# Edges dealt to partitions in runs of four, and selection matmuls of 128 rows, in a graph attention kernel

## The chip, the cores and the metric

One Trainium2 chip, one core of it. The metric is the device time of one execution in microseconds (us), as the median of several runs. The kernel is written by engine: PE (matmuls), DVE (vector), ACT (scalar and activation), POOL (general, and the issuer of gathers and scatters) and SP (the issuer of plain DMAs) each have their own program, and they wait for each other by semaphores.

## The reference

50,000 nodes of 256 features, 50,000 edges sorted by destination, 64 attributes an edge. Cut to the part around the change:

```python
xn = layernorm(x)
m = xn @ W_n2m.T                             # 128 wide
q, k, v = m @ Wq.T + bq, m @ Wk.T + bk, m @ Wv.T + bv     # 4 heads of 32
e = (edge_attr @ W_edge.T) @ We.T            # per edge
alpha = sum(q[dst] * (k[src] + e), per head) * scale
alpha = softmax of alpha over the edges of one dst
out = segment_sum((v[src] + e) * alpha, dst) # per node
out = gate(out, m @ Wskip.T + bskip) @ W_m2n.T
x = x + out + linear_attention(xn)
x = x + layernorm(x) @ W_ffn.T + b
```

## The kernel before

Seven stages run one after the other (`STAGES`): setup, project, attend, softmax, readout, aggregate, combine. Each sweeps over 98 units (`NU`) of 512 nodes or 512 edges (`U = T * P`, with `T = 4` tiles of `P = 128` partitions; the last unit overlaps the one before it). In a sweep every engine's body takes unit j, and works on older units for the later steps of the pipeline (`st.back(n)`); buffers rotate by `st.slot(n)`. Between the stages data go through tables in DRAM.

- setup loads the weights and the edge lists, turns the indices of source, destination and target row into columns (PE, line 438, then DVE, line 397), and fills `sel_w` and `sel_m`, the matrices of 0 and 1 used in aggregate. They have `WR = 13` rows.
- project makes k, v, q and skip of all nodes (`kvqs_tab`).
- attend: POOL gathers k and v of the source and q of the destination for every edge, four gathers of 128 edges each (lines 738 and 744), while SP loads the edge attributes (`at_ea`, line 700), stores v + e (`vj_tab`, line 716) and the raw scores (`score_tab`). Edge t*128 + p of a unit lies in partition p, tile t. Beside this, in the same sweep, the sums of the linear attention are made.
- softmax: all scores come back at once, one unit a partition, 4 heads x 512 edges along the row. Because edges are sorted by destination, maximum and sum per destination are scans along the row on DVE (lines 988, 1014). Weights go out as `wgt_tab`: per unit 12 rows (three bf16 parts of 4 heads) and one row that says whether an edge has the destination of the one before.
- aggregate, per unit: SP loads `vj` (line 1154) and `wg`, 13 x 512 bf16 (line 1159). PE turns vj into columns (four transposes to `psV`, line 1185), turns the running sums of the unit three before back into rows (four transposes to `psR`, line 1192), and spreads the weights over 128 partitions with two matmuls of 13 rows and 512 columns, `psW` with `sel_w` (line 1197) and `psG` with `sel_m` (line 1198), in this order. ACT copies psV to `vT` (line 1208) and psR to `rows` (line 1213). DVE scans the unit before (line 1238: run = psG * run + msg, along the 512 edges) and then multiplies msg = vT * psW (line 1244). SP stores `rows` to `run_tab` (line 1172). POOL scatters one of four tiles of positions a unit (line 225).
- combine gathers each node's last running sum from `run_tab` and finishes all the rest, in halves of units.

Buffers of the aggregate loop that bound how far an engine runs ahead: vj, wg, run and rows four each, vT, msg, psV, psW, psG and psR two each.

Of the kernel before, what the change touches and what calls it, by code (L numbers as in the profile page):

```python
# [32 lines left out]
BF16 = mybir.dt.bfloat16  # L33
# [5 lines left out]
P = 128  # L39
N, D = 50000, 256  # L40
E, R = 50000, 64
C, H = 128, 4
# [4 lines left out]
T = 4  # L47
U = T * P
NU = -(-N // U)
# [5 lines left out]
WR = 3 * H + 1  # L55
# [175 lines left out]
def setup(nc, A, K):  # L231

    with ExitStack() as ctx:
# [25 lines left out]
        keep = t.sb("keep", [NU, U])  # L259
        no_edge = t.sb("no_edge", [POS_ROWS, N // POS_ROWS], I32)  # L260
        zero_row = t.sb("zero_row", [1, C])
        sel_w = t.sb("sel_w_f", [WR, C])
        sel_m = t.sb("sel_m_f", [WR, C])
        psA = t.psum("setup_psA", [P, 512])
        psB = t.psum("setup_psB", [P, 512])
        psC = t.psum("setup_psC", [P, 512])
# [47 lines left out]
        with nc.Block() as block:  # L314
# [117 lines left out]
            @block.tensor  # L432
            def _(pe):
                pe.wait_ge(const_done, 1)
                pe.wait_ge(rows_ready, 1)
                for f, ps in ((src_f[:], psE), (dst_f[:, 1:U + 1], psF), (row_f[:], psG)):
                    for n in range(T):
                        mm = nc.tensor.transpose(ps[:, n * NU:(n + 1) * NU], f[:, n * P:(n + 1) * P],
                                                 K.ident[0:NU, 0:NU])
                    mm.then_inc(cols_turned, 1)  # L440
                pe.wait_ge(weights_in, 16 * len(loads))
                nc.tensor.transpose(psD[0:R, 0:C], we_nat[:], K.ident[:]).then_inc(weights_turned, 1)
                for n in range(4):
                    mm = nc.tensor.transpose(psA[:, n * P:(n + 1) * P], kvqs_nat[:, n, :], K.ident[:])
                mm.then_inc(weights_turned, 1)
                for c in range(DC):
                    nc.tensor.transpose(psB[:, c * P:(c + 1) * P], n2m_nat[:, c * P:(c + 1) * P], K.ident[:])
                for c in range(DC):
                    mm = nc.tensor.transpose(psB[:, (DC + c) * P:(DC + c + 1) * P], m2n_nat[:, c, :], K.ident[:])
                mm.then_inc(weights_turned, 1)  # L450
                for i in range(DC):
                    for o in range(DC):
                        mm = nc.tensor.transpose(psC[:, i * D + o * P:i * D + (o + 1) * P],
                                                 ffn_nat[:, o, i * P:(i + 1) * P], K.ident[:])
                mm.then_inc(weights_turned, 1)
                pe.wait_ge(weT_ready, 1)

                nc.tensor.matmul(psH[0:R, 0:C], wedge_nat[:], weT[:], start=True, stop=True).then_inc(edgeT_ready, 1)
# [195 lines left out]
def attend(nc, A, K):  # L654

    with ExitStack() as ctx:
# [33 lines left out]
            "at_prod_done", "at_sc_done", "at_scT_done", "at_scT_copied")  # L690

        def edge_tiles(dram, st):
            return unit_rows(dram, st).rearrange("(t p) d -> p t d", p=P)

        with nc.Block() as block:
            @block.sync
# [237 lines left out]
def softmax(nc, A, K):  # L934
# [3 lines left out]

    with ExitStack() as ctx:
        t = Tools(nc, ctx)  # L940
        score = t.sb("sm_score", [NU, H, U])
        fwd = t.sb("sm_fwd", [NU, H, U])
        whole = t.sb("sm_whole", [NU, H, U])
# [7 lines left out]
        psX = t.psum("sm_psX", [P, P])  # L951
        psY = t.psum("sm_psY", [P, P])
        psZ = t.psum("sm_psZ", [P, P])
        score_in, wgt_out, vec, hand_ready, turned, carry_ready, turned_back, shifted, prob_ready, wgt_ready = t.sems(
            "sm_score_in", "sm_wgt_out", "sm_vec", "sm_hand_ready", "sm_turned", "sm_carry_ready",
            "sm_turned_back", "sm_shifted", "sm_prob_ready", "sm_wgt_ready")
        BEFORE = U - DUP

# [3 lines left out]
        with nc.Block() as block:  # L962
            @block.sync
            def _(sp):
                sp.dma_start(score[:].rearrange("u h e -> u (h e)"),
                             K.score_tab.rearrange("(u r) e -> u (r e)", r=H * T)).then_inc(score_in, 16)
                sp.wait_ge(wgt_ready, 1)
                sp.dma_start(K.wgt_tab.rearrange("(u r) e -> u (r e)", r=WR),
                             wgt[:].rearrange("u h e -> u (h e)")).then_inc(wgt_out, 16)
                sp.wait_ge(wgt_out, 16)  # L970

            @block.vector
            def _(dve):
# [42 lines left out]
                    chained(ins)  # L1016

                dve.wait_ge(score_in, 16)
                scan_units(0, *scans[0], score, fwd)
                scan_units(1, *scans[1], fwd, whole)  # L1020
                nc.vector.tensor_tensor(score[:], score[:], whole[:], ALU.subtract).then_inc(shifted, 1)
# [12 lines left out]

            @block.scalar
            def _(act):
                act.wait_ge(shifted, 1)
                nc.scalar.activation(prob[:].rearrange("u h e -> u (h e)"), score[:].rearrange("u h e -> u (h e)"),
                                     ACT.Exp, scale=SCALE).then_inc(prob_ready, 1)
# [87 lines left out]
def aggregate(nc, A, K):  # L1127


    with ExitStack() as ctx:  # L1130
        t = Tools(nc, ctx)
        vj = [t.sb(f"ag_vj{s}", [P, T, C]) for s in range(4)]
        wg = [t.sb(f"ag_wg{s}", [WR, U], BF16) for s in range(4)]
        vT = [t.sb(f"ag_vT{s}", [P, U]) for s in range(2)]
        msg = [t.sb(f"ag_msg{s}", [P, U]) for s in range(2)]
        run = [t.sb(f"ag_run{s}", [P, U]) for s in range(4)]
# [7 lines left out]
        v_turned, v_copied, w_spread, msg_done, run_done, run_turned, rows_done, pos_done = t.sems(  # L1144
            "ag_v_turned", "ag_v_copied", "ag_w_spread", "ag_msg_done", "ag_run_done", "ag_run_turned",
            "ag_rows_done", "ag_pos_done")
        pos_out = K.aggregate_pos_out

        with nc.Block() as block:
            @block.sync  # L1150
            def _(sp):
                def load(st):
                    st.wait_free(sp, v_turned, slots=4)
                    sp.dma_start(vj[st.slot(4)][:], unit_rows(K.vj_tab, st).rearrange("(t p) d -> p t d", p=P)
                                 ).then_inc(vj_in[st.slot(4)], 16)
                    st.wait_free(sp, w_spread, slots=4)
                    frm = (K.wgt_tab[st.j * WR:(st.j + 1) * WR, :] if st.static else
                           K.wgt_tab[bass.ds(st.j * WR, WR), :])
                    sp.dma_start(wg[st.slot(4)][:], frm).then_inc(wg_in[st.slot(4)], 16)

                def body(st):
                    if st.static and st.j == 0:
                        load(st)
                        load(st.ahead(1))
                    if st.ahead(2).valid():
                        load(st.ahead(2))
                    done = st.back(4)
                    if done.valid():
                        done.wait(sp, rows_done)
                        if done.last():  # L1170
                            done.back(1).wait_dma(sp, rows_out)
                        sp.dma_start(unit_rows(K.run_tab, done).rearrange("(t p) d -> p t d", p=P),
                                     rows[done.slot(4)][:]).then_inc(rows_out[done.slot(4)], 16)
                sweep(sp, NU, 4, 4, body, cycle=4, reach=2)
                for s in range(4):
                    sp.wait_ge(rows_out[s], 16 * len(range(s, NU, 4)))

            @block.tensor
            def _(pe):
                def body(st):  # L1180
                    if st.valid():
                        st.wait_dma(pe, vj_in)
                        st.wait_free(pe, v_copied)
                        for n in range(T):
                            mm = nc.tensor.transpose(psV[st.s][:, n * P:(n + 1) * P], vj[st.slot(4)][:, n, :], K.ident[:])
                        mm.then_inc(v_turned, 1)
                    late = st.back(3)
                    if late.valid():
                        late.wait(pe, run_done)
                        late.wait_free(pe, rows_done)  # L1190
                        for n in range(T):
                            mm = nc.tensor.transpose(psR[late.s][:, n, :], run[late.slot(4)][:, n * P:(n + 1) * P], K.ident[:])
                        mm.then_inc(run_turned, 1)
                    if st.valid():
                        st.wait_dma(pe, wg_in)
                        st.wait_free(pe, run_done)
                        nc.tensor.matmul(psW[st.s][:], K.sel_w[:], wg[st.slot(4)][:], start=True, stop=True)
                        nc.tensor.matmul(psG[st.s][:], K.sel_m[:], wg[st.slot(4)][:], start=True, stop=True
                                         ).then_inc(w_spread, 1)
                sweep(pe, NU, 4, 3, body, cycle=4)  # L1200

            @block.scalar
            def _(act):
                def body(st):
                    if st.valid():
                        st.wait(act, v_turned)
                        st.wait_free(act, msg_done)
                        nc.scalar.copy(vT[st.s][:], psV[st.s][:]).then_inc(v_copied, 1)
                    late = st.back(3)
                    if late.valid():  # L1210
                        late.wait(act, run_turned)
# [34 lines left out]

            @block.gpsimd
            def _(pool):
                def body(st):
                    st.wait(pool, pos_done)  # L1250
                    if st.last():
# [366 lines left out]
class Kept:  # L1618


    def __init__(self, nc, ctx, out):
# [18 lines left out]
        self.neg_half = t.sb("neg_half", [P, T])  # L1640
        self.minus_one = t.sb("minus_one", [P, 1])
        self.head_mask = t.sb("head_mask", [P, P])
        self.sel_w = t.sb("sel_w", [WR, C], BF16)
        self.sel_m = t.sb("sel_m", [WR, C], BF16)
        self.not_done = t.sb("not_done", [P, 1])
        self.last_unit = t.sb("last_unit", [P, 2])
        self.mixv, self.mixo = [t.sb(n, [P, DC, D]) for n in ("mixv", "mixo")]
# [64 lines left out]
```

## Time and profile before

| | us |
|---|---|
| median of 3 runs | 3721.34 (3698.66 to 3721.58) |
| the profiled execution | 3717.35 |
| its span, first to last instruction | 3715.6 |
| setup, until the first load of project | 48 |
| project | 48 to 745 |
| attend | 745 to 1759 |
| softmax and readout | 1760 to 1863 |
| aggregate | 1863 to 2153 |
| combine | 2154 to 3716 |

Over the span PE is busy 87%, DVE 78%, POOL 72%, ACT 54%. The mean granted clock of PE is 0.930 of full speed; it has two levels, 1.2 GHz (shown as 0.50) and 2.4 GHz (1.00). These shares are means over stages with different limits, so each stage is read by itself. In a timeline, a row has start, duration, engine, line, operation, output <- inputs, and, in brackets, how long the engine stood idle before and what ended that. Matmul durations include the pipeline, so the distance from start to start tells what a step costs.

### The profile page before, as it was taken

To read this page: it belongs to the slowest core of one execution; us is meant where nothing else is said; L and a number is where in the kernel's file an instruction comes from. 1 tells how busy PE (TensorE), PEld (TensorE's weight loads), DVE (VectorE), ACT (ScalarE), POOL (GpSimd) and SP (SyncE) were. 2 spreads that over 40 slices of the span, in tenths; PEclk is the share of its full clock that TensorE was granted. 3 is DMA by queue.
4 is the path that set the end of the run, shared out by engine and by line. 5 is a ranking of instruction groups with operands and counts; after the bars stand their busy time and mean duration, and the time that the engine had idled before them with its cause. 6 is when DMAs were issued, how large, how long until landed. Compare 5 with 4: busy or idle time off the path is not lost. (4 is left out here: it accounts for less than half of the span.)

```text
span 3715.6 us, 84077 instructions
## 1 busy us (share of the span) xinstructions
PE 3248.4 (87%) x20933; PEld 2755.7 (74%) x20933; DVE 2893.8 (78%) x7476; ACT 1996.9 (54%) x4420; POOL 2664.4 (72%) x3464
## 2 busy tenths in 40 slices
PE   3877889888989999898099979999999999999998
PEld 2544556677878888787055568998999889999998
DVE  4666677777778777786867768888888888888887
ACT  2444455533333333332034467777777777777776
POOL 4655567677777777776033368888888888888886
PEclk8999999989999999999555589999999999999999
DMA  4999999965555555554079933333333333333332
GB/s 128 211 207 199 210 242 255 245 194 165 168 167 169 166 167 166 167 166 126 14 170 186 190 107 101 100 100 99 102 102 102 101 101 101 100 99 101 102 102 69
DMA packets 440153, 535.66 MB, mean 144 GB/s; under 512 B 119685, under 2 KB 326813, under 8 KB 427361
## 3 DMA queue, kind: packets, MB, share of 16 engines
q1 hardware_dynamic: 383652, 432.00, 43.7%
q0 software_dynamic: 56448, 103.06, 11.1%
q8 instruction: 20, 0.33, 0.0%
q14 instruction: 33, 0.26, 0.0%
HBM read 326.83 MB, written 208.03 MB: 144 GB/s over the span
## 5 line engine op out<-in xcount | busy, mean ns | idle before, releaser
L1344 POOL DMA_INDIRECT cb_ax<-run_tab,cb_last_edge x392 | 432.1, 1102 | 110.0 <-issue 90.1
L738 POOL DMA_INDIRECT at_kv<-kvqs_tab,at_idx x392 | 391.0, 997 | 120.1 <-issue 119.1
L744 POOL DMA_INDIRECT at_qd<-kvqs_tab,at_idx x392 | 373.3, 952 | 119.4 <-issue 118.5
L920 ACT ACTIVATE at_ex<-at_z,minus_one 128x512 f32<-128x512 f32 x196 | 141.7, 723 | 568.9 <-DVE at_z L779 568.9
L1605 ACT ACTIVATE cb_xm<-cb_x,cb_sh,cb_rs 128x256 f32<-128x256 f32 x392 | 214.7, 595 | 323.4 <-POOL cb_rs L1362 281.6
L551 DVE TENSOR_TENSOR pj_pr<-pj_psP,b_kvqs 128x512 f32<-128x512 f32 x392 | 243.3, 683 | 176.0 <-DMA kvqs_tab<-pj_pr 174.8
L889 PE MATMUL at_acc<-at_xn,at_phi 128*128 128x257 f32 x1568 | 374.9, 382 | 0.0
L225 POOL DMA_INDIRECT pos_tab<-pj_pos x294 | 299.6, 1019 | 83.3 <-issue 75.7
L179 PE MATMUL at_psK<-mixk_high,at_xnT_low 128*128 128x256 f32 x784 | 248.5, 317 | 84.3 <-DVE at_z L779 84.1
L628 ACT ACTIVATE pj_xn<-pj_x,pj_mr 128x256 f32<-128x256 f32 x392 | 214.2, 595 | 194.5 <-DVE pj_mr L557 193.8
L889 PEld LDWEIGHTS at_acc<-at_xn,at_phi 128*128 128x128 f32 x1568 | 286.4, 192 | 33.9 <-issue 0.4
L225 POOL DMA_INDIRECT pos_tab<-ag_pos x98 | 95.1, 971 | 297.7 <-DVE ag_pos L1220 292.6
L1427 DVE TENSOR_TENSOR cb_xnT_low<-cb_psT,cb_xnT_high 128x512 fp32r<-128x512 f32 x196 | 135.6, 692 | 174.8 <-ACT cb_xnT_high L1575 173.4
L1371 POOL TENSOR_TENSOR cb_qnT_low<-cb_qnF,cb_qnT_high 128x512 fp32r<-128x512 f32 x196 | 253.5, 1293 | 11.7 <-ACT cb_qnT_high L1593 4.0
L179 PEld LDWEIGHTS at_psK<-mixk_high,at_xnT_low 128*128 128x128 f32 x784 | 151.9, 194 | 123.2 <-DVE at_z L779 110.0
L179 PE MATMUL pj_psP<-kvqsT_high,pj_mT_low 128*128 128x512 f32 x392 | 187.2, 477 | 46.3 <-DVE pj_pr L551 46.2
L181 PE MATMUL at_psK<-mixk_high,at_xnT_high 128*128 128x256 f32 x784 | 225.4, 287 | 0.0
L180 PE MATMUL at_psK<-mixk_low,at_xnT_high 128*128 128x256 f32 x784 | 225.2, 287 | 0.0
L179 PE MATMUL cb_psQ<-mixq_high,cb_xnT_low 128*128 128x256 f32 x784 | 221.8, 283 | 0.0
L180 PE MATMUL cb_psQ<-mixq_low,cb_xnT_high 128*128 128x256 f32 x784 | 221.7, 283 | 0.0
L181 PE MATMUL cb_psQ<-mixq_high,cb_xnT_high 128*128 128x256 f32 x784 | 221.6, 283 | 0.0
L181 PE MATMUL cb_psY<-ffnT_high,cb_xmT_high 128*128 128x256 f32 x784 | 220.6, 281 | 0.0
(264 smaller groups left out, 11906.4 us busy)
## 6 DMA issues: line engine op xcount, KB each, us to landing
kvqs_tab<-pj_pr SPq DMA_DIRECT2D x98, 1024.0 KB
pj_x<-in_x_dram SPq DMA_DIRECT2D x98, 512.0 KB, 10.4
at_x<-in_x_dram SPq DMA_DIRECT2D x98, 512.0 KB, 4.3
cb_x<-in_x_dram SPq DMA_DIRECT2D x196, 256.0 KB, 2.8
out_dram<-cb_y SPq DMA_DIRECT2D x196, 256.0 KB, 2.0
vj_tab<-at_vj SPq DMA_DIRECT2D x98, 256.0 KB, 2.6
ag_vj<-vj_tab SPq DMA_DIRECT2D x98, 256.0 KB, 5.7
run_tab<-ag_rows SPq DMA_DIRECT2D x98, 256.0 KB, 5.8
```

Of the source, the lines that this page charges most:

```text
L179: nc.tensor.matmul(out, lhs.low[cols], rhs.high[row], start=start, stop=False)
L180: nc.tensor.matmul(out, lhs.high[cols], rhs.low[row], start=False, stop=False)
L181: return nc.tensor.matmul(out, lhs.high[cols], rhs.high[row], start=False, stop=stop)
L225: nc.gpsimd.indirect_dma_start(out=K.pos_tab[:, :], out_offset=bass.IndirectOffsetOnAxis(ap=pos[:, n:n + 1], axis=0), in_=pos[:, T + n:T + ...
L551: nc.vector.tensor_tensor(pr[done.s][:, n, :], psP[n][:], K.b_kvqs[:], ALU.add).then_inc(p_added, 1)
L628: nc.scalar.activation(xn[st.s][:, n, :], xt[st.slot(4)][:, n, :], ACT.Identity, scale=mr[st.s][:, n, 0:1], bias=mr[st.s][:, n, 1:2]).then ...
L738: nc.gpsimd.indirect_dma_start(out=kv[st.slot(6)][:, n, :], out_offset=None, in_=K.kvqs_tab.rearrange("n (a c) -> (n a) c", a=2), in_offse ...
L744: nc.gpsimd.indirect_dma_start(out=qd[st.slot(6)][:, n, :], out_offset=None, in_=K.kvqs_tab.rearrange("n (a c) -> (n a) c", a=4), in_offse ...
L889: mm = nc.tensor.matmul(acc[c][:], phi[late.s][:, n, c * P:(c + 1) * P], xn[late.slot(6)][:, n, :], start=first, stop=late.last() and n == ...
L1344: nc.gpsimd.indirect_dma_start(out=ax[st.slot(8)][:, n, 0, :], out_offset=None, in_=K.run_tab[:, :], in_offset=bass.IndirectOffsetOnAxis(a ...
L1371: nc.gpsimd.tensor_tensor(qnT[b.s].low[:], qnF[b.s][:], qnT[b.s].high[:], ALU.subtract).then_inc(S["Nl"], 1)
L1605: nc.scalar.activation(xm[d.s][:, n, :], x1[d.slot(4)][:, n, :], ACT.Identity, scale=rs[d.s][:, n:n + 1], bias=sh[d.s][:, n:n + 1]).then_i ...
```

## The change

The edges of a unit are dealt differently: edge p*4 + t lies in partition p, tile t, so that a partition's four rows are one run in DRAM. That holds for the loads of edge attributes, the store and load of `vj_tab` and the store of `run_tab`. So that the scans still go in the order of edges, the source and destination columns are turned with a step of four (PE, setup), the scores are put in order by four copies ahead of the first scan (two on DVE, two on ACT), ACT writes vT with a step of four elements, and PE reads run with a step of four for psR. Target rows and positions keep their order. Apart from that, `sel_w`, `sel_m` and the tiles of `wg` get 128 rows in place of 13; the added ones are zero: those of `wg` are cleared by POOL once, at the start of aggregate, and SP waits for that before its first load. The load of `wg` itself stays 13 rows.

```diff
 setup:
-        sel_w = t.sb("sel_w_f", [WR, C])
-        sel_m = t.sb("sel_m_f", [WR, C])
+        sel_w = t.sb("sel_w_f", [P, C])
+        sel_m = t.sb("sel_m_f", [P, C])
...
-                for f, ps in ((src_f[:], psE), (dst_f[:, 1:U + 1], psF), (row_f[:], psG)):
+                for f, ps, along in ((src_f[:], psE, "u (p t) -> u t p"), (dst_f[:, 1:U + 1], psF, "u (p t) -> u t p"),
+                                     (row_f[:], psG, "u (t p) -> u t p")):
                     for n in range(T):
-                        mm = nc.tensor.transpose(ps[:, n * NU:(n + 1) * NU], f[:, n * P:(n + 1) * P],
+                        mm = nc.tensor.transpose(ps[:, n * NU:(n + 1) * NU], f.rearrange(along, t=T)[:, n, :],
                                                  K.ident[0:NU, 0:NU])
 attend:
-            return unit_rows(dram, st).rearrange("(t p) d -> p t d", p=P)
+            return unit_rows(dram, st).rearrange("(p t) d -> p t d", t=T)
 softmax:
+        raw = t.sb("sm_raw", [NU, H, U])
...
-                sp.dma_start(score[:].rearrange("u h e -> u (h e)"),
+                sp.dma_start(raw[:].rearrange("u h e -> u (h e)"),
...
                 dve.wait_ge(score_in, 16)
+                for h in range(0, H, 2):
+                    nc.vector.tensor_copy(score[:, h, :].rearrange("u (p t) -> u t p", t=T),
+                                          raw[:, h, :].rearrange("u (t p) -> u t p", t=T)).then_inc(score_set, 1)
+                dve.wait_ge(score_set, H)
                 scan_units(0, *scans[0], score, fwd)
...
+                act.wait_ge(score_in, 16)
+                for h in range(1, H, 2):
+                    nc.scalar.copy(score[:, h, :].rearrange("u (p t) -> u t p", t=T),
+                                   raw[:, h, :].rearrange("u (t p) -> u t p", t=T)).then_inc(score_set, 1)
 aggregate:
-        wg = [t.sb(f"ag_wg{s}", [WR, U], BF16) for s in range(4)]
+        wg = [t.sb(f"ag_wg{s}", [P, U], BF16) for s in range(4)]
...
+                sp.wait_ge(wg_zero, 4)
...
-                    sp.dma_start(vj[st.slot(4)][:], unit_rows(K.vj_tab, st).rearrange("(t p) d -> p t d", p=P)
+                    sp.dma_start(vj[st.slot(4)][:], unit_rows(K.vj_tab, st).rearrange("(p t) d -> p t d", t=T)
...
-                    sp.dma_start(wg[st.slot(4)][:], frm).then_inc(wg_in[st.slot(4)], 16)
+                    sp.dma_start(wg[st.slot(4)][0:WR, :], frm).then_inc(wg_in[st.slot(4)], 16)
...
-                        sp.dma_start(unit_rows(K.run_tab, done).rearrange("(t p) d -> p t d", p=P),
+                        sp.dma_start(unit_rows(K.run_tab, done).rearrange("(p t) d -> p t d", t=T),
...
-                            mm = nc.tensor.transpose(psR[late.s][:, n, :], run[late.slot(4)][:, n * P:(n + 1) * P], K.ident[:])
+                            mm = nc.tensor.transpose(psR[late.s][:, n, :], run[late.slot(4)][:].rearrange("c (p t) -> c t p", t=T)[:, n, :],
+                                                     K.ident[:])
...
-                        nc.scalar.copy(vT[st.s][:], psV[st.s][:]).then_inc(v_copied, 1)
+                        nc.scalar.copy(vT[st.s][:].rearrange("c (p t) -> c t p", t=T),
+                                       psV[st.s][:].rearrange("c (t p) -> c t p", t=T)).then_inc(v_copied, 1)
...
             def _(pool):
+                for s in range(4):
+                    nc.gpsimd.memset(wg[s][:], 0.0).then_inc(wg_zero, 1)
 Kept:
-        self.sel_w = t.sb("sel_w", [WR, C], BF16)
-        self.sel_m = t.sb("sel_m", [WR, C], BF16)
+        self.sel_w = t.sb("sel_w", [P, C], BF16)
+        self.sel_m = t.sb("sel_m", [P, C], BF16)
```

## Rows read from the trace of the kernel before

**Rows 1.** The page's 40 slices of the span: PE busy, and its granted clock, in tenths.
```profile
PE   3877889888989999898099979999999999999998
PEclk8999999989999999999555589999999999999999
```

**Rows 2.** Busy times of a stretch of the aggregate stage, with the columns' names.
```profile
core 0: us, PE busy (x) PEld busy (x) DVE busy (x) ACT busy (x) POOL busy (x), PEclk, DMA share, GB/s
1950.00:2000.00 50.00, 48.63 (x171) 28.59 (x170) 34.44 (x52) 19.93 (x34) 16.49 (x17) 0.50 0.94 186
```

**Rows 3.** Waits, 1863 to 2153 us: who <- for whom: us in total, times, longest.
```profile
DVE ag_msg L1244 <- PE ag_psG L1198: 78.5, 96, 5.0
...
PE ag_psV L1185 <- DMA ag_vj<-vj_tab: 6.5, 2, 5.2
```

**Rows 4.** Timeline of one step in the loop of the aggregate stage.
```profile
1991.16 1.11 PE L1185 MATMUL ag_psV<-ident,ag_vj 128*128 128x128 f32 x4
1991.32 0.69 DVE L1244 TENSOR_TENSOR ag_msg<-ag_vT,ag_psW 128x512 f32<-128x512 f32 x1 [0.85 <-PE ag_psG L1198]
...
1992.07 1.06 PE L1192 MATMUL ag_psR<-ident,ag_run 128*128 128x128 f32 x4
1992.13 1.28 DVE L1238 TENSOR_TENSOR_SCAN ag_run<-ag_psG,ag_run,ag_msg 128x512 f32<-128x512 f32 x1
1992.38 0.59 ACT L1208 COPY ag_vT<-ag_psV 128x512 f32<-128x512 f32 x1 [1.42 <-PE ag_psV L1185]
...
1993.06 0.60 PE L1197 MATMUL ag_psW<-ag_wg,sel_w 13*128 13x512 bf16 x1
...
1993.46 0.63 PE L1198 MATMUL ag_psG<-ag_wg,sel_m 13*128 13x512 bf16 x1
...
1994.02 1.11 PE L1185 MATMUL ag_psV<-ident,ag_vj 128*128 128x128 f32 x4
```

**Rows 5.** Timeline, DVE in the first steps of the aggregate stage.
```profile
1870.52 0.69 DVE L1244 TENSOR_TENSOR ag_msg<-ag_vT,ag_psW 128x512 f32<-128x512 f32 x1
...
1871.24 1.28 DVE L1238 TENSOR_TENSOR_SCAN ag_run<-ag_psG,ag_run,ag_msg 128x512 f32<-128x512 f32 x1
...
1872.50 0.69 DVE L1244 TENSOR_TENSOR ag_msg<-ag_vT,ag_psW 128x512 f32<-128x512 f32 x1
```

**Rows 6.** Timeline, PE at the end of the aggregate stage.
```profile
2145.69 1.97 PE L1192 MATMUL ag_psR<-ident,ag_run 128*128 128x128 f32 x8
2147.91 1.11 PE L1192 MATMUL ag_psR<-ident,ag_run 128*128 128x128 f32 x4 [0.26 <-DVE ag_run L1238]
```

**Rows 7.** Busy times of two half microseconds there, columns as in rows 2.
```profile
2148.50:2149.00 0.50, 0.50 (x3) 0.12 (x1) 0.00 (x0) 0.00 (x0) 0.00 (x0) 0.50 0.95 288
2149.00:2149.50 0.50, 0.03 (x1) 0.00 (x0) 0.00 (x0) 0.44 (x1) 0.00 (x0) 0.99 1.01 282
```

**Rows 8.** Busy times of two stretches of project, columns as in rows 2.
```profile
220.00:240.00 20.00, 15.03 (x65) 10.09 (x66) 13.96 (x44) 9.82 (x19) 10.84 (x15) 1.00 0.98 215
...
560.00:580.00 20.00, 17.19 (x76) 11.52 (x74) 14.71 (x45) 10.62 (x22) 13.67 (x19) 1.00 1.00 270
```

**Rows 9.** Timeline, PE in combine, at a clock of 1.00.
```profile
2187.10 0.66 PE L1481 MATMUL cb_psT<-ident,cb_xn 128*128 128x128 f32 x4 [0.64 <-ACT cb_xn L1563]
...
2187.51 0.47 PE L1487 MATMUL cb_psQ<-b_parts,ones 128*128 128x512 f32 x1
```

**Rows 10.** Two instructions by tile: durations in ns (least, median, most), starts, shapes.
```profile
L397 DVE TENSOR_SCALAR src_cols<-setup_psE x1: 845/845/845, 25.6 to 25.6; 128x392 int32<-128x392 f32 x1
...
L1033 DVE CAST sm_wgt<-same x1: 421/421/421, 1845.7 to 1845.7; 98x512 bf16<-98x512 f32 x1
```

**Rows 11.** Groups of instructions, POOL until 60 us: busy us, mean ns, idle before.
```profile
L360 POOL MEMSET no_edge<- 125x400 int32 x1 | 0.4, 421 | 0.0
...
L331 POOL MEMSET ident<- 128x128 f32 x1 | 0.2, 205 | 0.0
```

**Rows 12.** The page's costliest groups: the kv gathers of attend.
```profile
L738 POOL DMA_INDIRECT at_kv<-kvqs_tab,at_idx x392 | 391.0, 997 | 120.1 <-issue 119.1
```

More of the change, by code:

```diff
@@ L953, in softmax @@
         psZ = t.psum("sm_psZ", [P, P])
-        score_in, wgt_out, vec, hand_ready, turned, carry_ready, turned_back, shifted, prob_ready, wgt_ready = t.sems(
-            "sm_score_in", "sm_wgt_out", "sm_vec", "sm_hand_ready", "sm_turned", "sm_carry_ready",
+        score_set, score_in, wgt_out, vec, hand_ready, turned, carry_ready, turned_back, shifted, prob_ready, wgt_ready = t.sems(
+            "sm_score_set", "sm_score_in", "sm_wgt_out", "sm_vec", "sm_hand_ready", "sm_turned", "sm_carry_ready",
             "sm_turned_back", "sm_shifted", "sm_prob_ready", "sm_wgt_ready")
@@ L1146, in aggregate @@
             "ag_rows_done", "ag_pos_done")
-        pos_out = K.aggregate_pos_out
+        pos_out, wg_zero = K.aggregate_pos_out, t.sem("ag_wg_zero")
         with nc.Block() as block:
```

## The prediction

> **What bounds the kernel now.** I read the page's forty slices first, to find the stages: PE is busy everywhere, but its granted clock, 9 to 10 tenths elsewhere, is 5 tenths in four slices, and in three of those PE is still shown 9 tenths busy [rows 1]. The first of the four is the softmax, where PE has nothing to do; the other three are the aggregate stage. So I went to the busy times by stretch: in 1950 to 2000 us PE is busy 48.6 of 50 us at a clock of 0.50, which is the 1.2 GHz level, and the DMA engines are busy 0.94 at 186 GB/s [rows 2]. Two resources are near full there at once, and both edits bear on this stage. Third, the waits of the stage: the multiplication that makes the messages on DVE waited 78.5 us in 96 waits for the second selection matmul on PE, while PE waited only 6.5 us for a load of vj, nearly all of it in one first wait [rows 3]. So PE paces the stage; DVE is next, and DMA is not yet late.
>
> The timeline of one step shows how [rows 4]. PE goes round once in 2.86 us (psV at 1991.16, again at 1994.02): 0.91 us from psV to psR, 0.99 to psW, 0.40 to psG, 0.56 to the next psV. DVE's message runs 0.69 us, the scan starts 0.81 us after the message did and runs 1.28 us, so DVE needs 2.09 us and then waits. The first steps, in which PE has no psR to make, show DVE nearly without a wait: a message at 1870.52, the scan at 1871.24, the next message at 1872.50, 1.98 us a step [rows 5]. That is the floor that DVE sets.
>
> **Does the clock rise? (selection matmuls of 128 rows)** Before, each step has eight transposes of 128 rows and two matmuls of 13 rows, and the clock stays at 1.2 GHz to the end of the sweep. Then the selection matmuls stop. PE makes eight transposes from 2145.69 and four from 2147.91, nothing else [rows 6], and at 2149.0 the granted clock goes from 0.50 to 0.99, the 2.4 GHz level [rows 7]. PE was not busier in that stretch than in a step; it had a pause in it. What was missing were the 13-row matmuls. I conclude that those count for little in what the chip takes as activity, and that the same 512 columns with 128 rows count like the transposes. The change gives them 128 rows, so the clock should rise within the first steps. Will it stay? At 2.4 GHz PE will pause for a good part of each step; in 220 to 240 us of the project stage PE is busy 15.0 of 20 us, with transposes and matmuls of 128 rows, and the clock is 1.00 throughout [rows 8].
>
> The Trainium skill, page "TensorE: Matmul & The Clock Gate", Part 4, speaks against this: it says that transposes don't count as PE being busy, and that the full clock does not come on for them. This case's trace does not agree: twelve transposes alone came before the rise [rows 6, 7]. By that page only the two padded matmuls would count and the clock could stay at 1.2 GHz, which is the first rival below.
>
> **Aggregate, the term that decides.** PE at 2.4 GHz: four transposes take 0.41 us there (2187.10 to 2187.51) [rows 9], against 0.91 at the low level, and the two selection matmuls half of 0.40 + 0.56, 0.48 us. One step: 0.41 + 0.41 + 0.48 = 1.30 us, with the gaps of the step kept some 1.5 us. That is under DVE's 2.09, so DVE becomes the bound, and the gain is what DVE waits for PE: 78.5 us, less the first wait of 5.0 us, which is for the start of the stage, 73.5 us [rows 3]. The same from the step: 97 x (2.86 - 2.09) = 74.7 us; I take 73.5. At the floor of 1.98 us [rows 5] it would be 85. Until the clock rises a step or two still wait 0.8 us each: minus 1.7.
>
> What could keep DVE waiting instead:
> - psR's transposes now load every fourth f32 column of run, and ACT writes vT with a step of 16 bytes. No PE or ACT row of before has such a step. The nearest row is DVE's: 392 elements written 16 bytes apart took 845 ns [rows 10], 2.16 ns each, in place of some 1.3 for a message of 512 in 0.69 us [rows 4]. From below: no price, PE 1.5 us. From above, with 2.16 ns for each of 128 columns: 0.28 us a transpose, psR 1.11, PE 2.2 us, 0.1 above DVE, 97 x 0.1 = 10 us lost. I take none, since a load runs beside the matmul before it. ACT from above: 0.59 x 2.16/1.35 = 0.95 us for vT plus 0.59 for rows is 1.5 us, still hidden.
> - The Trainium skill, "SBUF — State Buffer" (its note on SBUF cachelines), says the same in general: 16-byte lines, and a penalty for every access that goes to a new line. It gives no figure, so nothing is added to the sum; its rule is the third rival.
> - DMA. vj in and run out move as 2 KB runs in place of 512 B. Each step moves 256 + 256 + 13 KB, 538 kB; at 2.09 us that is 257 GB/s, against 186 now. The project stage, with runs of 4 and 8 KB, shows 215 GB/s in 220 to 240 us and 270 in 560 to 580, both with the engines full [rows 8]. So it should just fit, and this is the second rival.
>
> **What is added.** Aggregate: POOL clears four tiles of 128x512 bf16 before SP may load. MEMSETs took 205 ns for 128x128 f32 and 421 ns for 125x400 int32 [rows 11]; 0.3 us each between them, 1.3 us, all of it in the open since the first load waits (0.8 to 2.0 as bounds). Behind it on SP are the first loads, then everything. Softmax: two strided copies of 98x512 each on DVE and ACT before the first scan, in parallel. By the strided row 845 x 512/392 = 1.10 us each [rows 10], 2.2 us with 0.1 for the semaphore 2.3; by a plain 98x512 pass of 421 ns [rows 10] 0.9. I take 2.3, as the writes are strided. The wider tiles of setup and the strided transposes there are a dozen instructions, under 1 us either way.
>
> **What I cost at nothing.** Attend: ea and vj move in longer runs. But POOL issues eight gathers a step without rest, 391.0 us busy and 120.1 us of issue time for the kv half [rows 12], the qd half alike, so twice 511 us of about 1010; it waits for nobody, and shorter transfers beside it release nothing. If gathers changed their cost with the new order of edges by 1%, that would be 8 us either way. Project and combine: same instructions, same order of rows in the tables.
>
> **Sum.** 73.5 - 1.7 - 1.3 - 2.3 = 68.2 us off. The profiled execution took 3717.35 us (span 3715.6, so 1.8 around it): 3649. It lies 4.0 us under the median of the runs shown, 3721.34, so 3653 for a median of runs; I say 3652.
>
> **Rivals.**
> 1. *The clock stays at 1.2 GHz* (the added rows are zeros, and count for nothing; the change doesn't do what it says). PE goes on pacing. What could go are the gaps around the 13-row matmuls: 0.99 against 0.91, and 0.56 against 0.40 [rows 4], 0.24 us a step, 0 to 23 us in all, less 5.3 for the rest: 3704 to 3727. For it: nothing in the trace has zero operands to compare. Against it: the rise at 2149.
> 2. *DMA becomes the bound.* At 215 GB/s a step takes 2.50 us: 97 x (2.86 - 2.50) = 35 us, less 5.3, so 3692; at 240 GB/s 2.24 us, 60 - 5.3, 3666. For it: 0.94 full now [rows 2], full in the project stage [rows 8]. Against it: fewer, longer packets, and 282 GB/s just as the aggregate drains [rows 7]. DVE would then wait for ACT's vT, and ACT for psV behind a load.
> 3. *Strided weight loads on PE, slower than before.* PE has 0.41 + 0.48 = 0.89 us beside psR; from 0.49 us a transpose on (0.89 + 4 x 0.49 = 2.86) the step is longer than now. Were a strided load eight times as long as a transpose is now, 0.82 us, a step took 4.17 us, 97 x 1.31 = 127 us more, 3854. For it: the page on SBUF. Against it: DVE's strided row is 1.6 times, not five.
>
> **How the numbers follow.** Forecast 0.66 (its own range 3636 to 3666, from DVE's floor of 1.98 to PE's 2.2 us), DMA 0.18, clock 0.10, strided loads 0.06. About 1%, 37 us, is what a measurement of this kernel can tell from no change: faster means below 3684. The forecast and two thirds of the DMA case lie there, 0.79; the clock rival and the rest of DMA within 1%, 0.15; strided loads slower, 0.06. The range 3630 to 3692 takes the forecast with some spread of runs, and the DMA case; what it leaves out is 0.16.
>
> **What would show it.** Right: in the aggregate stage a clock of 1.00 from the second or third step on, a step of about 2.1 us, DVE's wait for psG near nothing, vj's loads landing sooner, the stage near 220 us, and a first scan of the softmax about 2 us later. Wrong: a clock of 0.50 (rival 1); a full DMA share with DVE or PE waiting for vj (2); psR's weight loads several times as long (3); or a change of the attend stage by over 10 us, which I have at nothing.

## The result, and the profile after

Eleven runs of each kernel on one chip: 3687.21 us in the median (3674.27 to 3704.03) against 3717.06 before (3697.26 to 3733.02), a ratio of 0.9933 [0.9907, 0.9958]. The change is faster by about 0.7%, some 30 us. The forecast was 3652; the time lies in its range, just under that of the second rival, and 3 us above the 3684 below which the forecast counted a time as faster.

Stages of the two profiled executions, in us (each begins and ends with the first and last instruction of its lines; "step" is the mean time from one weight load of psW to the next):

| | before | after |
|---|---|---|
| span | 3715.6 | 3684.4 |
| project | 693.2 | 686.0 |
| attend | 1013.7 | 1011.8 |
| softmax | 86.5 | 88.3 |
| aggregate | 287.9 | 257.3 |
| one step of aggregate | 2.859 | 2.526 |

Nearly all of the 31.2 us is the aggregate stage, 30.6. Project's 7.2 is nothing that was changed, and is given back in small parts after the aggregate (combine 3.0 more, the stretches between the stages 3.7); below, project varies by tens of us from run to run.

The page of the kernel after, its slices of PE, clock and DMA, to set beside [rows 1]:

```profile
PE   3877889889999999999056679999999999999998
PEclk8999999989999999999588989999999999999999
DMA  4999999955555555554079933333333333333332
```

Only the softmax's slice is left at 5 tenths of clock. In the three slices after it PE is no longer full at a low clock but 5 or 6 tenths busy at a high one. The DMA line is now the one to look at: 7, 9, 9 tenths in those slices. Busy times of three stretches, columns as in rows 2:

```profile
1864.00:1866.00 2.00, 2.00 (x9) 1.22 (x8) 2.00 (x4) 1.38 (x2) 0.97 (x1) 0.52 0.71 189
1866.00:1868.00 2.00, 1.94 (x15) 1.41 (x14) 2.00 (x4) 1.94 (x3) 0.97 (x1) 1.00 0.64 136
1882.00:2032.00 150.00, 96.72 (x565) 67.19 (x564) 111.69 (x167) 83.80 (x112) 54.35 (x56) 0.91 0.99 202
```

The clock rises at about 1866 us, in the third step, from the 1.2 GHz level to 2.4 GHz, as forecast. But over 150 us of the loop neither PE (97 of 150 us) nor DVE (112) nor ACT (84) is near full, and the DMA share is 0.99, at 202 GB/s. In the waits from 1868 to 2120 us, which answer to [rows 3]:

```profile
PE ag_psV L1197 <- DMA ag_vj<-vj_tab: 75.7, 57, 3.9
...
DVE ag_msg L1258 <- PE ag_psG L1211: 19.8, 15, 3.3
```

DVE's wait for PE fell from 78.5 to 19.8 us, and PE's wait for the loads of vj rose from 6.5 to 75.7. Another 18.6 us DVE waits for ACT's copy of vT, which itself waits 96.6 us for psV. The wait moved up the chain: DMA, then PE, then ACT and DVE. Where PE has its data, a step is as short as forecast; the timeline, beside [rows 4]:

```profile
1887.03 0.65 PE L1197 MATMUL ag_psV<-ident,ag_vj 128*128 128x128 f32 x4 [2.27 <-DMA ag_vj<-vj_tab]
...
1887.52 0.64 PE L1204 MATMUL ag_psR<-ident,ag_run 128*128 128x128 f32 x4
...
1888.00 0.38 PE L1210 MATMUL ag_psW<-ag_wg,sel_w 128*128 128x512 bf16 x1
...
1888.43 0.60 PE L1197 MATMUL ag_psV<-ident,ag_vj 128*128 128x128 f32 x4
```

PE goes round in 1.40 us (1887.03 to 1888.43), after it had waited 2.27 us for vj. So the clock's part of the forecast came true, and something on the DMA side took more than half of it back. What holds the DMA engines, the bytes or something else, is what the experiments were for.

### The profile page after: what moved, and what is told of

Its sections match the earlier page's. It is cut to its first block and busy times, and to the rows that moved or that the text cites. A ratio compares the mean times of both kernels' runs of the same rounds, so it can differ in the third digit from the quotient of the medians.

```text
span 3684.4 us, 84085 instructions
## 1 busy us (share of the span) xinstructions
PE 3139.8 (85%) x20933; PEld 2712.5 (74%) x20933; DVE 2892.1 (78%) x7478; ACT 2032.1 (55%) x4422; POOL 2666.2 (72%) x3468
## 5 line engine op out<-in xcount | busy, mean ns | idle before, releaser
L739 POOL DMA_INDIRECT at_kv<-kvqs_tab,at_idx x392 | 388.7, 992 | 120.1 <-issue 119.1
L890 PE MATMUL at_acc<-at_xn,at_phi 128*128 128x257 f32 x1568 | 383.8, 389 | 0.0
L179 PE MATMUL cb_psY<-ffnT_high,cb_xmT_low 128*128 128x256 f32 x784 | 220.7, 282 | 0.0
L180 PE MATMUL cb_psY<-ffnT_low,cb_xmT_high 128*128 128x256 f32 x784 | 220.1, 281 | 0.0
```

What stands on the lines that cost most here:

```text
L179: nc.tensor.matmul(out, lhs.low[cols], rhs.high[row], start=start, stop=False)
L180: nc.tensor.matmul(out, lhs.high[cols], rhs.low[row], start=False, stop=False)
L739: nc.gpsimd.indirect_dma_start(out=kv[st.slot(6)][:, n, :], out_offset=None, in_=K.kvqs_tab.rearrange("n (a c) -> (n a) c", a=2), in_offse ...
L890: mm = nc.tensor.matmul(acc[c][:], phi[late.s][:, n, c * P:(c + 1) * P], xn[late.slot(6)][:, n, :], start=first, stop=late.last() and n == ...
```

## The experiments

They ran on other chips, where before took 3752 to 3765 us, so each is compared by its ratio to before on its own chip, and by the length of its stages. "Aggregate" is the stage's length and "step" as above; "clock", "share" (of the DMA engines, as the profile counts it, so that it can come out a little above 1) and GB/s are of 150 us in its loop. The traces kept of before and after are from the first chip, so stages are also compared across chips; the ratios are not.

| run | project | aggregate | step | clock | share, GB/s | ratio [95%] |
|---|---|---|---|---|---|---|
| before | 693.2 | 287.9 | 2.859 | 0.50 | 0.92, 186 | |
| after | 686.0 | 257.3 | 2.526 | 0.91 | 0.99, 202 | 0.9933 [0.9907, 0.9958] |
| e1_pad_only | 745.7 | 261.2 | 2.546 | 0.95 | 1.00, 198 | 0.9921 [0.9891, 0.9952] |
| e2_deal_only | 722.5 | 296.1 | 2.952 | 0.50 | 0.98, 175 | 1.0042 [1.0024, 1.0059] |
| e3_no_scatter | 742.1 | 204.1 | 1.990 | 1.00 | 0.85, 270 | 0.9758 [0.9725, 0.979] |
| e4_lead3 | 740.5 | 257.3 | 2.517 | 0.92 | 1.04, 200 | 0.9907 [0.987, 0.9945] |
| e5_nowhere | 561.9 | 204.3 | 1.990 | | | 0.9368 [0.9327, 0.941] |
| e6_spread16 | 561.0 | 204.2 | 1.990 | 1.00 | 0.88, 270 | 0.9384 [0.9354, 0.9413] |
| e7_early4 | 769.6 | 204.0 | 1.990 | | | 0.9896 [0.9855, 0.9937] |
| e8_pad_spread16 | 560.9 | 204.8 | 1.988 | 1.00 | 0.98, 270 | 0.9344 [0.9313, 0.9375] |
| e9_before_spread16 | 561.2 | 286.2 | 2.842 | 0.50 | 0.67, 188 | 0.9551 [0.951, 0.9593] |
| e10_spread4 | 560.9 | 204.2 | 1.990 | 1.00 | 0.89, 270 | 0.9325 [0.9285, 0.9365] |
| e11_pad_spread8 | 560.9 | 204.5 | 1.988 | 1.00 | 1.00, 270 | 0.9313 [0.9282, 0.9344] |
| e12_pad_spread2 | 561.1 | 212.0 | 2.062 | 0.99 | 1.05, 261 | 0.9374 [0.9344, 0.9404] |

### Which half of the change does it: e1 and e2

e1 is the kernel before with the 128-row padding alone:

```
-        sel_w = t.sb("sel_w_f", [WR, C])
-        sel_m = t.sb("sel_m_f", [WR, C])
+        sel_w = t.sb("sel_w_f", [P, C])
+        sel_m = t.sb("sel_m_f", [P, C])
...
-        wg = [t.sb(f"ag_wg{s}", [WR, U], BF16) for s in range(4)]
+        wg = [t.sb(f"ag_wg{s}", [P, U], BF16) for s in range(4)]
...
```

and with it the four memsets, SP's wait for them and the load into rows 0 to 12. e2 is the kernel after with just these undone.

> The kernel before, with the selection matmuls of 128 rows alone; edges are dealt as before, in runs of 512 B. Both theories: the clock of the aggregate stage rises. Theory S (the 4-byte position scatters that POOL issues hold each DMA engine for about 1 us a step): runs of 512 B need 1024 x 27 ns / 16 = 1.7 us a step, plus 1 us, so a step of 2.7 to 2.8 us, the stage some 8 us shorter than before, 3710 us in all beside 3717 of before. Theory B (the DMA engines can't move this mix of loads and stores at more than some 215 GB/s): the same bytes, so the step of the changed kernel, 2.5 us, 3685 us.

> The changed kernel with the selection matmuls at 13 rows again: runs of four alone. All theories: the clock of the aggregate stage stays at 0.50, PE paces it at 2.8 to 2.86 us a step, and the copies of the softmax are extra: 3717 to 3722 us, no gain against 3717 of before. DMA share of the stage under 0.94. Should it be as fast as the changed kernel, the clock was not what gave the gain.

The padding alone gives the whole gain: 0.9921 against 0.9933, with intervals that overlap, and nearly the same step, 2.546 against 2.526 us. The dealing alone leaves the clock low. Busy times in the loop, first e1, then e2:

```profile
1953.00:2103.00 150.00, 90.18 (x544) 60.35 (x558) 112.16 (x169) 60.26 (x111) 54.45 (x56) 0.95 1.00 198
```

```profile
1925.00:2075.00 150.00, 142.50 (x499) 84.50 (x498) 101.64 (x150) 74.32 (x99) 47.81 (x50) 0.50 0.98 175
```

e2 is 0.4% slower than before. The copies of the softmax are 1.6 us of that (88.1 against 86.5). Its step of aggregate is longer as well, 2.952 against 2.859 us: PE waits 7.5 of the 150 us for vj, and the DMA share is 0.98, where less than 0.94 was expected. Whether the runs of four or the chip does this is not shown, as there is no trace of before on that chip. So rows of zeros do raise the clock, transposes of strided columns don't lower it, and runs of four edges are no gain here, with the clock low or up. That e1's step comes within 1% of after's, with vj moved in 512-byte runs in the one and 2 KB in the other, is also the first sign that the length of these runs does not set the pace. It fits theory B of the expectation, in which bytes pace the step; theory S, the scatter, had asked for 2.7 to 2.8 us.

### Bytes, lead, or the scatter: e3 and e4

Three things could pace a DMA-bound step: the bytes of vj and run; loads issued too late; or the fourth position scatter of each unit, which POOL issues in this stage (up to 128 words of 4 B, the positions of the tile's last edges). e3 leaves that scatter out of the aggregate, and with it DVE's copy of the positions, 0.16 us a step:

```
-                def position(st):
-                    st.wait_dma_free(dve, pos_out, T - EARLY)
-                    nc.vector.tensor_copy(pos[st.slot(4)][:], K.cols_at(K.pos_cols, st.j)).then_inc(pos_done, 1)
...
-                    scatter_positions(nc, K, pos[st.slot(4)], range(EARLY, T), pos_out[st.slot(4)])
```

e4 issues each load of vj and of the weights a step earlier:

```
-                    if st.ahead(2).valid():
                         load(st.ahead(2))
+                    if st.ahead(3).valid():
+                        load(st.ahead(3))
```

> The changed kernel without the position scatter in the aggregate stage (it leaves out the fourth tile's scatter, and DVE's copy of its positions), so a quarter of the nodes reads a row of zeros in combine. Theory S: DMA needs 1.5 us a step without it, DVE becomes the bound, a step of 2.0 to 2.1 us, the stage some 215 us in place of 257, 3645 us in all. Theory B: 2.5 us a step, 3685 us. Theory L (loads are issued too late): 2.5 us, 3685 us.

> The changed kernel with each load of aggregate issued one step earlier (three units ahead in place of two, same four buffers). Theory L (the loads are late because SP issues them behind the store of the step, and their latency is what DVE waits for): a step of 2.1 to 2.2 us, 3650 to 3660 us. Theories S and B (the DMA engines are full): the same work in the queue, 2.5 us a step, 3683 to 3688 us.

The lead changes nothing (step 2.517, share 1.04). Without the scatter the stage takes 204.1 us and a step 1.990, the floor of DVE that rows 5 showed, 1.98; DVE's copy has no part in this, since e6 below has it and the same step. Busy times of e3 in the loop:

```profile
1945.00:2095.00 150.00, 112.90 (x733) 84.71 (x750) 139.87 (x151) 113.09 (x151) 0.00 (x0) 1.00 0.85 270
```

The engines move 270 GB/s at a share of 0.85: more than the 257 that the forecast asked of them, with room. The bytes of this stage are not the limit, so theory B falls; at most 50 kB of scattered words (98 x 128 x 4 B) are worth 53 us. Theory S had the cause, and too high a price for runs of 512 bytes.

### What about a scatter is dear: e5, e6 and e7

e5 sends all target rows out of the table, so that the same scatters are issued and nothing is written. e6 puts the position words 64 bytes apart; they are 4 bytes as before. Its edit, with `SPREAD = 16`, in seven places of this kind:

```
-            in_=pos[:, T + n:T + n + 1], in_offset=None, bounds_check=N - 1, oob_is_err=False,
+            in_=pos[:, T + n:T + n + 1], in_offset=None, bounds_check=N * SPREAD - 1, oob_is_err=False,
...
-                                              (K.pos_cols[:, :, 0:T], psG, 1, 0)):
+                                              (K.pos_cols[:, :, 0:T], psG, SPREAD, 0)):
...
-        self.pos_tab = dram("pos_tab", (N, 1), I32)
+        self.pos_tab = dram("pos_tab", (N * SPREAD, 1), I32)
```

Combine then loads a table of which one word in sixteen counts. e7 is e3 with the fourth scatter moved to project (`EARLY = 4`), where the other three are.

> The changed kernel with every target row set to the value that lies outside the table, so that all 392 scatters are issued and none of their elements is written (this leaves out all positions; combine reads the row of zeros). If the writes of 4 bytes are what holds the DMA engines (theory S), the aggregate stage falls to DVE's step, 2.0 us, some 205 us, and project, which issues three scatters a step, falls too, to 500 to 600 us from 690 to 745. If issuing a scatter or its place in the queue is the cost, both stages stay as in the changed kernel, 257 us and 690 to 745.

> The changed kernel with the positions 64 bytes apart in DRAM in place of 4 (the table is 16 times as long, its filling in setup takes some 10 us more, and combine reads 256 bytes a partition for them in place of 16). Theory S-line (neighbouring 4-byte words written at almost the same time hold each other up, since edges sorted by destination write into a few lines): a scatter gets cheap, the aggregate stage falls towards 205 us and project towards 550 us, the whole to some 3500 us. Theory S-element (each small write costs the same wherever it goes): no fall of the two stages, the whole 10 us slower than the changed kernel.

> The changed kernel with all four scatters of a unit in project and none in aggregate (a constant from 3 to 4; the scatter and the copy of positions are taken out of aggregate). If the scatters of a step go one after another at a fixed price of about 2.4 us, which pace project already (three of them, 7.0 to 7.6 us a step), project gets 2.4 us a step longer, some 235 us, and the whole 235 - 53 = 180 us slower. If project is paced by its bytes and the scatter adds only some tenths, project gets 10 to 60 us longer and the whole comes out within 30 us of the changed kernel.

e5 shows that issuing scatters holds nothing up here; writing does, and in project too, where the stage falls to 561.9 us. Its trace has as many packets in POOL's queue as that of e6, 3462 and 3458 in 300 to 500 us. e6 writes every word and is as fast as e5. Two views of project at 300 to 500 us, first the kernel after, then e6:

```profile
300.00:500.00 200.00, 160.35 (x651) 106.35 (x651) 134.55 (x411) 99.32 (x192) 122.41 (x164) 0.96 1.01 219
```

```profile
300.00:500.00 200.00, 198.02 (x868) 136.40 (x867) 180.88 (x543) 131.26 (x254) 163.27 (x219) 1.00 0.81 285
```

PE goes from 160 to 198 of 200 us busy, the DMA share from 1.01 to 0.81, and what is moved from 219 to 285 GB/s. On e6's own chip e3, whose project is that of after, has 152 us, 1.01 and 190 GB/s there. Project is bound by PE in e6. So 4-byte writes as such are cheap, and what is dear is that they go to neighbouring words: the edges are sorted by destination, so the last edges of one tile have targets close together in the table.

e7 moves the price and does not remove it. Its aggregate is e3's, 204.0, its project 27.5 us longer in the profiled executions, and its ratio, 0.9896, is no better than that of e1 or e4. A scatter holds its stage up by about half a microsecond in either place: (257.3 - 204.1) / 98 = 0.54 us in the aggregate, and (742.1 - 561.0) / 294 = 0.62 in project, from e3 and e6, at the least, since in e6 PE bounds project. For the step from e3 to e7 the profiled executions give 27.5 / 98 = 0.28, which is uncertain, since project varies; by the ratios, each to before on the same chip, e7 is 0.0138 or some 52 us behind e3, 0.53 a scatter.

### Does it depend on the padding, and how far apart is enough: e8 to e12

e8 is before with the padding and 64 bytes; e9 before with 64 bytes alone, at 13 rows; e10 after with 16 bytes; e11 and e12 before with the padding and 32 and 8 bytes.

> The kernel before with two edits: selection matmuls of 128 rows, and positions 64 bytes apart; edges dealt in runs of 512 B as before. If the runs of four matter once the scatter is cheap (1024 packets of 512 B a step against 256 of 2 KB), a step of the aggregate stage takes 2.1 to 2.4 us and the whole is 10 to 40 us slower than the same with runs of four (3522 us beside 3752 of before). If they don't, the step is DVE's, 1.97 to 2.0 us, and the whole is 2 to 4 us faster than with them, by the copies of the softmax: 3518 to 3520 us.

> The kernel before with positions 64 bytes apart alone; selection matmuls of 13 rows. Project falls to 561 us as in the run with both. The clock of the aggregate stage stays at 0.50 and PE paces it: 2.8 to 2.86 us a step, 280 to 288 us for the stage, so the whole is some 80 us slower than with the matmuls of 128 rows: 3600 us beside 3752 of before. That difference is what the higher clock is worth where DMA leaves room, the term that the prediction had at 73.5 us.

> The changed kernel with positions 16 bytes apart in place of 64. If writes hold each other up only within the same 16 or 32 bytes or so, most of the gain is there: aggregate 204 to 215 us, project 561 to 590. If the piece is 64 bytes or longer, four words still share it, and the stages lie between: project 590 to 690, aggregate 215 to 250.

> Selection matmuls of 128 rows and positions 32 bytes apart, edges dealt as before: half the table to fill of the 64-byte form, so setup some 6 us shorter. If 32 bytes are apart enough, project 561 and aggregate 204 us, 3513 us in all; if not, project is over 570 us and the whole slower than at 64 bytes.

> Selection matmuls of 128 rows, edges dealt as before, positions 8 bytes apart in place of 4. At 16 bytes project took 561 us and aggregate 204, but the DMA engines of project were busier than at 64 (0.84 against 0.77), so the price falls by degrees. If it is set by how many of the words share a piece of some size, 8 bytes halve it: project 561 to 620 us, aggregate 204 to 215, 3510 to 3570 us in all beside 3763 of before. If only whole 16-byte pieces help, project stays at 680 to 745 and aggregate at 250 to 260.

The most telling pair is the DMA view of before and e9, 150 us of the loop in each. The bytes are nearly the same; what differs is the words' place (and the chip). Before:

```profile
DMA packets 57631, 27.85 MB, mean 186 GB/s; under 512 B 3975, under 2 KB 57631, under 8 KB 57631
...
q1 hardware_dynamic: 55985, 27.82, 90.6%
q0 software_dynamic: 1646, 0.03, 1.0%
```

and e9:

```profile
DMA packets 58395, 28.23 MB, mean 188 GB/s; under 512 B 4033, under 2 KB 58395, under 8 KB 58395
...
q1 hardware_dynamic: 56731, 28.20, 66.5%
q0 software_dynamic: 1664, 0.03, 0.8%
```

The columns are packets, MB and the time that the packets took as a share of 16 engines. POOL's queue, which carries the scatters, has 1.0% in the one and 0.8% in the other, so its own row betrays nothing. The price shows in SP's queue, whose packets of vj and run take 90.6% of the engines' time beside neighbouring words and 66.5% beside spread ones. It lies in few packets, as a count over the packets of the two traces shows: those of 512 bytes have a median of 27 ns in both traces, but of the 52,985 in before's 150 us 1389 took over 100 ns, up to 4.2 us and 584 us in sum, and of the 53,673 in e9's only 170, up to 0.6 us and 38 us in sum.

In e9 the aggregate is hardly shorter (286.2), since PE at 1.2 GHz paces it. With both cures, e8, it is 204.8: the clock is worth 81.4 us once the scatter is cheap, and 30 us as it was. Busy times in the loop, first e9, then e8:

```profile
1771.00:1921.00 150.00, 150.00 (x525) 88.65 (x524) 106.75 (x158) 61.41 (x105) 51.12 (x53) 0.50 0.67 188
```

```profile
1779.00:1929.00 150.00, 111.31 (x733) 76.70 (x750) 145.18 (x226) 81.26 (x151) 72.87 (x76) 1.00 0.98 270
```

The spacing alone gives 0.9551 (of e9's stages only project is clearly shorter than in the trace of before, 561.2 against 693.2), and both 0.9344.

From 16 to 64 bytes apart a step takes 1.988 to 1.990 us; at 8 bytes 2.062, with a share of 1.05, and project is cured at 8 already (561.1). With cheap scatters the runs of four still don't pay: e8, with 512-byte runs, has e6's step, though its DMA share is 0.98 against 0.88. e11 is the fastest of all, 3507.3 us in the median where before took 3762.86 on the same chip: 0.9313 [0.9282, 0.9344]. It is 12 us ahead of e8, 10 or 11 of them because there is less table to fill in setup: project begins at 50.4 us, in e8 at 61.1. e10's 0.9325 can't be told from it.

What in the memory or on the way to it makes neighbouring words dear was not tried, nor whether it is the words of one scatter or those of successive ones that get in each other's way. The Trainium skill, "DMA: Bandwidth & Descriptors", Specifications, says that a transfer below 512 B is done as a read-modify-write; such words may well hold one another up where they share a piece of memory. But by that rule alone the words of e6 would cost what those of after do, and they don't: 1.990 against 2.526 us a step.

## Why the prediction was wrong, point by point

- **What bounds the kernel before.** PE at 1.2 GHz, with DVE next: right. e9 confirms it from the other side: with the DMA engines at 0.67, before's step stays at 2.842 us.
- **Does the clock rise.** Right, and by the third step. Rival 1 fell. e1 and e2 show that the 128 rows do it, zeros though 115 of them are. Whether transposes count, where the Trainium skill, "TensorE: Matmul & The Clock Gate", Part 4, says no, rests on [rows 6, 7] still; the runs, whose steps have both, add nothing to it. The clock did not stay at 1.00: 0.91 over the loop of after, 1.00 in e3 and e6, where PE doesn't wait for vj.
- **Aggregate, 73.5 us.** The right term, less than half collected. Where DMA leaves room the clock takes 81.4 us off (e9 to e8), to a step of 1.99, the floor of 1.98 that rows 5 gave, at which the forecast put 85. With the scatter as it is, 30.6 us came off the stage, where the forecast's terms for it (73.5 - 1.7 - 1.3) gave 70.5. That is the miss: 3687 for 3652.
- **The step that failed is the bullet on DMA.** It priced the load in bytes, 538 kB a step against 215 to 270 GB/s, both read as what full engines can do, and said "it should just fit". Bytes were not the limit (270 GB/s at 0.85 in e3), POOL's scatter was put at nothing without a reason, where its words side by side held the stage up by 53 us (after to e3), and the relief that it hoped for from longer packets did not come (e1). The figures to see it by were in [rows 2]: a share of 0.94 of a 2.86 us step is 2.69 us of the engines' time in each step, which is already more than DVE's 2.09. A step of 2.69 would have given 97 x 0.17 = 16 us off; 2.53 and 30.6 us came, so this is a rough sign and no bound.
- **Rival 2, DMA becomes the bound.** Right in kind, and in what would wait for what: DVE for ACT's vT, ACT for psV, psV for a load. It is close in size by luck: 2.50 us and 3692 against 2.526 and 3687, from a rate of 215 GB/s as the limit, while the same engines move 270 once the words lie apart. It had 0.18.
- **Rival 3, strided weight loads.** It fell. Weight loads of psR, strided, and psV, not, by tile in after (least, median, most, in ns):

```profile
L1204 PEld LDWEIGHTS ag_psR<-ident,ag_run x392: 195/209/231, 1866.3 to 2110.0; 128*128 128x128 f32 x196
...
L1197 PEld LDWEIGHTS ag_psV<-ident,ag_vj x392: 137/141/231, 1860.9 to 2106.1; 128*128 128x128 f32 x196
```

  A strided load takes 68 ns longer, and most of that lies beside the matmul before it: from psR's first load to that of psW are 468 ns in the median, against 437 in e1, whose loads are plain.
- **ACT.** Its strided write costs more than the upper bound of 0.95 us: the copy to vT has a median of 1082 ns where it was 0.59 us [rows 4]. It stayed hidden at a step of 1.99 (e10).
- **Softmax, 2.3 us.** Near, in part by luck: the stage is 1.8 us longer, and the scan starts 2.03 us after the copies. The price was read from a row of DVE; DVE's copy takes 0.64 us, not 1.10, but ACT's takes 1.10, and the scan waits for ACT:

```profile
1756.12 2.00 ACT L1045 COPY sm_score<-sm_raw 98x512 f32<-98x512 f32 x2 [5.86 <-DMA sm_raw<-score_tab]
1756.12 1.10 DVE L1022 COPY sm_score<-sm_raw 98x512 f32<-98x512 f32 x2 [10.41 <-DMA sm_raw<-score_tab]
1758.15 2.34 DVE L990 TENSOR_TENSOR_SCAN sm_fwd<-pen,sm_score 98x512 f32<-98x512 f32 x2 [0.94 <-ACT sm_score L1045]
```

- **Memsets, 1.3 us.** 1.97, inside the bounds of 0.8 to 2.0.
- **Attend at nothing.** Right: 1013.7 and 1011.8 us, and the kv gathers 388.7 us against 391.0 [rows 12].
- **Slips in the working.** Outside the four slices the clock's digits in [rows 1] are 8 and 9, not 9 to 10; 0.66 and two thirds of 0.18 make 0.78, not 0.79. Nothing hangs on either.

## What to carry to other kernels

Before a step is shortened, multiply the DMA share of its stage by the step: that is the engines' time in one step, and a rough sign of how short a step may get (2.69 us here, and 2.53 came), whatever the bytes are. Where the share is high at a rate that another stage of the same kernel exceeds, look for scattered words of a few bytes that land beside each other, and try them 16 or 32 bytes apart. A matmul of few rows that keeps PE at 1.2 GHz can be padded with zero rows, and two edits that come together are measured apart, for here one of them gained nothing.

## What the runs showed of the hardware that was not expected

- Position words of 4 B scattered side by side slow the other transfers, by long stalls of a few of their packets, and hardly show in their own queue: with the words 16 to 64 bytes apart project falls from between 686 and 746 us to 561, and the padded aggregate from 257 to 204. At 8 bytes the aggregate has 212.
- 512-byte and 2 KB runs gave the same step (1.988 and 1.990 us, e8 and e6) at a share of 0.98 and 0.88: the shorter runs cost the DMA engines some 0.2 us a step (0.98 x 1.988 less 0.88 x 1.990), which hardly held the step up.
- A write with a step of 16 bytes cost ACT nearly double (1082 ns for 128x512 f32, 0.59 us before), and the same copy of 98x512 took 1.10 us on ACT and 0.64 on DVE. PE's strided weight loads took 209 ns in place of 141, of which some 31 ns a step came into the open. The Trainium skill, "SBUF — State Buffer", on cachelines, has a penalty for each access to a new line; here it fell on the engines very unequally.
